# Transposing transfers with two row buffers in the expert stage, and the last weight quarters split between ScalarE and VectorE

## The chip, the cores and the metric

The kernel runs on one core of a Trainium2 chip. The metric is the device time of one execution in microseconds (us). The core has five engines, each with an instruction queue of its own that it works off in order: TensorE (PE, matmuls; PEld is its weight load), VectorE (DVE), ScalarE (ACT), GpSimd (POOL) and SyncE (SP, which here only issues transfers). Engines wait for each other on semaphores. A transfer that an engine issues runs on 16 shared DMA engines while the engine goes on.

## What is computed

Sixteen images of 256x256 pass through a wavelet transform with learned weights, an attention over 16 "splat" centres, a multi-head attention with 16 heads, and a mixture of eight experts of which each token takes two. The change touches the last part:

```python
m = _layernorm(x, ln2_g, ln2_b)
xt = m.reshape(-1, Dd)                                   # 4096 tokens of 256
probs = jax.nn.softmax(xt @ Wg, axis=-1)
wts, idx = jax.lax.top_k(probs, K)                       # K = 2 of 8 experts
wts = wts / jnp.sum(wts, axis=-1, keepdims=True)
h1 = jax.nn.gelu(jnp.einsum('td,edf->etf', xt, W1) + b1[:, None, :])
ye = jnp.einsum('etf,efd->etd', h1, W2) + b2[:, None, :]
sel = ye[idx, jnp.arange(T)[:, None], :]
return x + jnp.sum(wts[..., None] * sel, axis=1)
```

The kernel computes only the chosen experts.

## The kernel before

**Image stage.** `image_round(i)` (one on each engine) runs over rounds; in round i the engines work on several images at once: the second scores of image i, the first scores of image i+1, the front parts of images i+2 to i+4, and the ends of i-1 to i-3. Each engine's order in a round is written out by hand. On TensorE, `router_logits(i-3)` stands ahead of `context(i-1, 3)`, and `output_projection` follows.

The end of an image: VectorE's `residual` and `residual_stats`, GpSimd's `c_scales` (line 583), ScalarE's `expert_tokens` (line 832), which writes the normalised tokens `m`, GpSimd's `expert_inputs` (line 589), which multiplies by the gain (L592), adds the bias (L593) and stores a high and a low half, `mhl`, that SP's `store_mhl` writes to `m_rows` in HBM. TensorE turns `m` (`router_tokens`), ScalarE copies it (`router_tokens`, L840), TensorE computes the logits (`router_logits`), ScalarE copies those (L844).

Beside this the experts' weights are loaded and split. Image c brings one share: four quarters of 256 KB, n = 0, 1 of W1 and n = 2, 3 of W2. SP loads one into one of two buffers `wraw` (`load_weights`, line 433; it waits on `w_lo` for the buffer's last reader), ScalarE scales it by 64 (`scaled_weights`, L830, 0.63 us), and GpSimd rounds it to the high half and subtracts for the low half (`weights`, line 600, L614 and L619). In GpSimd's `image_round` the quarters 0 and 1 of image i-2 stand ahead of `expert_inputs(i-2)`, the quarters 2 and 3 behind it.

**Routing.** When the last logits are copied (`img_done_act`), VectorE begins a chain of small steps that chooses experts, ranks the tokens and builds two index lists: which token row belongs in each of 9984 slots, and where each result row goes.

**Expert stage.** The slots are worked off in NT = 39 tiles of 256, each of one expert. For a tile j:

- GpSimd's `gather(j)` (line 658) copies the tile's indices and issues two indirect transfers that bring 128 rows each from `m_rows` into `xg`: 256 high parts, 256 low parts and the two gate values. There is one `xg`, so it first waits for `xT_lo_ready`, that is for the copies of the tile before.
- TensorE's `turn(j)` (line 2057) transposes the high and low halves in eight operations into `px` and `py`; ScalarE's `rows_in` copies `px` to `xT_hi`, VectorE's `rows_in` (line 1543) forms the gates and copies `py` to `xT_lo`.
- TensorE's `up(j)` (line 2066): 48 matmuls into `big`; ScalarE's `hidden` applies the gelu; VectorE's `split(j)` (line 1535) makes the high and the low half of the result.
- TensorE's `down(j)` (line 2080): 48 matmuls into `acc`; VectorE's `rows_out(j)` scales by the gates and adds the bias; GpSimd's `scatter(j)` (line 665) adds the rows to the output in HBM by two indirect transfers. SP waits for these to land and hands the buffer `ys` back through `y_free`.

TensorE's order in the loop is `up(j+1)`, `turn(j+2)`, `down(j)`; GpSimd's is `gather(j+3)`, `scatter(j)`; VectorE's is `split(j)`, `rows_in(j+2)`, `rows_out(j)`. All are hardware loops over one tile.

## Time and profile before

| | us |
|---|---|
| median of 3 runs | 1092.79 (1088.64 to 1096.25) |
| the profiled execution | 1092.18 |
| its span, first to last instruction | 1090.4 |
| image stage, to the first step of the routing | 583.8 |
| routing, to the first gather | 50.8 |
| expert stage | 455.8 |

Busy shares over the span: TensorE 89%, VectorE 65%, ScalarE 48%, GpSimd 48%. A share over the span mixes the three stages; the rows below are taken from one stage each. In a row of the timeline the columns are start, length (us), engine, source line, operation, what is written and read, how many are merged in the row, and in brackets the idle time before it and what ended that.

### The profile page before, as it was taken

To read this page: it belongs to the slowest core of one execution; us is meant where nothing else is said; L and a number is where in the kernel's file an instruction comes from. 1 tells how busy PE (TensorE), PEld (TensorE's weight loads), DVE (VectorE), ACT (ScalarE), POOL (GpSimd) and SP (SyncE) were. 2 spreads that over 40 slices of the span, in tenths; PEclk is the share of its full clock that TensorE was granted. 3 is DMA by queue.
4 is the path that set the end of the run, shared out by engine and by line. 5 is a ranking of instruction groups with operands and counts; after the bars stand their busy time and mean duration, and the time that the engine had idled before them with its cause. 6 is when DMAs were issued, how large, how long until landed. Compare 5 with 4: busy or idle time off the path is not lost.

```text
span 1090.4 us, 25288 instructions
## 1 busy us (share of the span) xinstructions
PE 965.6 (89%) x7915; PEld 707.4 (65%) x7916; DVE 704.7 (65%) x1849; ACT 519.7 (48%) x1056; POOL 521.3 (48%) x624
## 2 busy tenths in 40 slices
PE   6999999999999999998851259999999999999994
PEld 5666555555555555554431248888888888888884
DVE  6988677777788878887634824454545454545452
ACT  4668565666677767766541223233333333333320
POOL 6011004445555555555684434555555555555543
PEclk9989898888899989998875569999999999999998
DMA  8001113333333333333235002222222312232320
GB/s 252 1 2 50 40 41 89 84 94 98 99 96 95 96 98 97 100 101 98 65 95 86 0 25 40 50 43 50 44 41 45 50 29 43 44 50 47 48 35 5
DMA packets 75869, 69.93 MB, mean 64 GB/s; under 512 B 22144, under 2 KB 68512, under 8 KB 75680
## 3 DMA queue, kind: packets, MB, share of 16 engines
q0 software_dynamic: 20240, 24.77, 14.2%
q1 hardware_dynamic: 54224, 43.64, 13.2%
q10 hardware_dynamic: 1344, 0.74, 0.3%
q8 instruction: 34, 0.56, 0.2%
q14 instruction: 27, 0.22, 0.1%
HBM read 35.00 MB, written 22.84 MB: 53 GB/s over the span
## 4 chain that ended last, share of the span: by engine, by line
PE 73%; DVE 15%; issue 5%; POOL 2%; ACT 2%; DMA 1%; ACTq 1%; POOLq 0%; DVEq 0%
PE big L2076 19%; PE acc L2086 19%; PE big L1764 6%; PE acc L1823 6%; DVE work L1269 4%; PE py L1757 3%; PE py L1735 3%; DVE work L1153 2%; PE acc L1735 2%; PE px L1705 2%; PE py L1835 2%; PE px L1713 1%; PE px L1697 1%; PE px L1682 1%; PE big L1658 1%
## 5 line engine op out<-in xcount | busy, mean ns | idle before, releaser
L1047 ACT ACTIVATE work<-big,work 128x256 f32<-128x256 f32 x312 | 122.4, 477 | 278.4 <-DVE work L1541 236.8
L2076 PE MATMUL big<-work,expert_w 128*128 128x256 f16 x1872 | 216.5, 274 | 3.2 <-ACT work L1040 2.1
L2086 PE MATMUL acc<-expert_w,work 128*128 x1872 | 212.2, 274 | 5.0 <-DVE work L1541 5.0
L1269 DVE TENSOR_REDUCE work<-big 128x4 f32<-128x1024 f32 x128 | 155.8, 1217 | 81.0 <-PE big L1764 80.8
L2076 PEld LDWEIGHTS big<-work,expert_w 128*128 x1872 | 183.0, 98 | 30.5 <-issue 3.6
L2086 PEld LDWEIGHTS acc<-expert_w,work 128*128 128x128 f16 x1872 | 182.3, 98 | 26.3 <-issue 5.2
L671 POOL DMA_INDIRECT out<-work,sidx x78 | 130.8, 1676 | 48.6 <-POOL sidx L668 33.6
L1764 PE MATMUL big<-work 64*128 64x256 f16 x1024 | 106.3, 295 | 17.3 <-DVE work L1269 12.7
L1562 DVE SCALAR_TENSOR_TENSOR work<-acc,work 128x256 f32<-128x256 f32 x78 | 34.2, 480 | 115.5 <-PE acc L2086 100.9
L663 POOL DMA_INDIRECT work<-m_rows,gidx x78 | 80.7, 1034 | 45.1 <-POOL gidx L660 33.3
L1541 DVE TENSOR_TENSOR work<-work 128x1024 bf16<-128x1024 f32 x78 | 95.6, 1226 | 2.7
L1764 PEld LDWEIGHTS big<-work 64*128 64x128 f16 x1024 | 31.3, 97 | 95.3 <-issue 64.1
L619 POOL TENSOR_TENSOR expert_w<-work,expert_w 128x512 bf16<-128x512 f32 x64 | 74.0, 1156 | 5.2
L825 ACT ACTIVATE expert_w<-big 128x1024 f32<-128x1024 f32 x64 | 65.3, 1020 | 14.7 <-PE big L1764 14.0
L579 POOL TENSOR_TENSOR work<-work,halfneg 128x4 f32<-128x4 f32 x16 | 16.2, 1015 | 114.7 <-DVE work L1257 114.7
L825 ACT ACTIVATE work<-big 128x1024 f32<-128x1024 f32 x64 | 65.1, 1018 | 9.7 <-PE big L1764 8.4
L614 POOL CAST expert_w<-work 128x512 f16<-128x512 f32 x64 | 39.0, 609 | 45.7 <-ACT work L830 28.9
L569 POOL TENSOR_TENSOR work<-work,halfneg 128x2 f32<-128x2 f32 x16 | 17.5, 1096 | 81.5 <-DVE work L1222 77.0
L753 ACT ACTIVATE expert_w<-expert_w,work 128x256 f32<-128x256 f32 x96 | 52.0, 592 | 3.8 <-POOL work L571 1.8
L1539 DVE CAST work<-work 128x1024 f16<-128x1024 f32 x78 | 53.5, 686 | 0.0
L668 POOL COPY sidx<-dst_idx 128x2 uint32 (+1 forms) x39 | 15.4, 395 | 79.3 <-DVE work L1562 79.3
L1547 DVE TENSOR_TENSOR work<-work 128x4 f32<-128x4 f32 x39 | 6.4, 165 | 67.7 <-PE py L2063 67.7
(318 smaller groups left out, 1661.5 us busy)
## 6 DMA issues: line engine op xcount, KB each, us to landing
work<-in_L_ffn_W SPq DMA_DIRECT2D x64, 256.0 KB, 2.9
work<-expert_w SPq DMA_DIRECT2D x96, 128.0 KB, 2.1
out<-expert_w SPq DMA_DIRECT2D x16, 256.0 KB, 2.2
out<-expert_w POOLq DMA_DIRECT2D x16, 256.0 KB, 4.9
m_rows<-work SPq DMA_DIRECT2D x16, 256.0 KB, 2.6
expert_w<-in_x SPq DMA_DIRECT2D x3, 1024.0 KB, 16.4
work<-m_rows,gidx POOLq DMA_INDIRECT x78, 2.9
out<-work,sidx POOLq DMA_INDIRECT x78, 3.9
```

The source lines that it names most:

```text
L619: g.tensor_tensor(lo[:, part_], raw, hi[:, part_], ALU.subtract).then_inc(w_lo.sem, 1)
L663: g.indirect_dma_start(xg[:, t, :].bitcast(U16), None, m_dram, bass.IndirectOffsetOnAxis(ap=gidx[:, t:t + 1], axis=0)).then_inc(x_in.sem, 16)
L671: g.indirect_dma_start(sums, bass.IndirectOffsetOnAxis(ap=sidx[:, t:t + 1], axis=0), ys[:, t, :], None, bounds_check=T - 1, oob_is_err=Fal ...
L825: s.activation(probs[u % 4].rearrange("p r c q -> p (r c q)"), big[:, 1, :], ACT.Exp, scale=float(DH) ** -0.5).then_inc(exp_done.sem, 1)
L1047: last = s.activation(hf[:, f, :], big[:, half, k * TT:(k + 1) * TT], ACT.Gelu_apprx_tanh, bias=b1e[:, bass.ds(e * FC + f, 1)], scale=1.0 ...
L1269: v.tensor_reduce(mx[:, :, :, u].rearrange("p c r -> p r c"), big[:, 0, :].rearrange("p (r c k) -> p r c k", r=2, c=NS), AX.X, ALU.max, ne ...
L1541: v.tensor_tensor(h_lo[:, sl], hf[:, sl], h_hi[:, sl], ALU.subtract).then_inc(split_done.sem, 1)
L1735: last = t_.matmul(dst[:, o * 256:(o + 1) * 256], w[:, c, o * P:(o + 1) * P], hhT[i % 3][:, c, :], start=(c == 0), stop=(c == NC - 1))
L1764: last = t_.matmul(dst[:, r * 512 + c * 256:r * 512 + (c + 1) * 256], x[rows, s, c * P:(c + 1) * P], y[rows, s, :], start=True, stop=True)
L1823: last = t_.matmul(acc[32 * j:32 * j + 32, n, :], vext[:, c, h, :], probs[(2 * n + j // 2) % 4][:, j % 2, c, :], start=(c == 0), stop=(c = ...
L2076: last = t_.matmul(dst, w[:, bass.ds(e * (NC * F) + (c * F + f * P), P)], x[:, c, :], start=(n == 0 and c == 0), stop=(n == 2 and c == NC ...
L2086: last = t_.matmul(acc[:, 2 * t, :], x[:, f, t * P:(t + 1) * P], w[:, bass.ds(e * (FC * D) + f * D, D)], start=(f == 0 and n == 0), stop=( ...
```

## The change

In the expert stage the eight transposes, the copies of `px` and `py` and their semaphores are removed. SP issues two transposing transfers for a tile instead, from the gathered rows straight into `xT`. `xg`, `xT` and the index buffer `gidx` exist twice, and the loops run over two tiles at a time, so that each buffer has a fixed place in the code. `gather(j)` waits for turn j-2 and for the gates of tile j-2, a turn for its rows and for `up(j-2)`. The waits on landed scatters, which SP handed on through `y_free`, are taken by GpSimd and VectorE themselves. VectorE's `rows_in` keeps the gates alone and moves one tile nearer: `rows_in(j+1)` stands where `rows_in(j+2)` stood.

In the image stage the last eight weight quarters (those of images 14 and 15, in the order `LAST_PARTS`) leave the rounds. SP loads them one after the other behind the store of image 13's tokens, six of them into old buffers of the scores' stacks and two into `wraw`. Of the six, ScalarE writes the high half straight from the raw values (`last_high`) and VectorE the low half in one operation (`last_low`); GpSimd does the last two, scaled by ScalarE, behind the tokens of image 15. The rounds end at image 15 on these four engines, and what followed is written out. In the diff below unchanged lines are left out, as are the new semaphores and the sizes of the old buffers.

```diff
+    LAST_PARTS = ((B - 2, 2), (B - 2, 3), (B - 2, 0), (B - 2, 1), (B - 1, 0), (B - 1, 1), (B - 1, 2), (B - 1, 3))
+    last_raw = [t[:, n:n + 512] for t in (kst_f[1], qst_f[1], kst_f[2]) for n in (0, 512)] + wraw
...
-    gidx, sidx = sb("gidx", [P, 2], U32), sb("sidx", [P, 2], U32)
+    gidx, sidx = [sb(f"gidx{u}", [P, 2], U32) for u in range(2)], sb("sidx", [P, 2], U32)
-    xg = v3(wk(2 * D + GW).bitcast(F16), 2)
+    wk(-at[0] % 8)
+    xT = [v3(wk(512).bitcast(U16), 4) for _ in range(2)]
+    xg = [v3(wk(2 * D + GW).bitcast(F16), 2) for _ in range(2)]
-    xT_hi = v3(wk(256).bitcast(F16), 2)
-    xT_lo = v3(wk(256).bitcast(BF16), 2)
+    xT_hi = [t[:, 0:NC, :].bitcast(F16) for t in xT]
+    xT_lo = [t[:, NC:2 * NC, :].bitcast(BF16) for t in xT]
...
+        def load_last(k):
+            c, n = LAST_PARTS[k]
+            if k < 6:
+                p_written.wait(sp, B - 3 + k // 4, 8)
+            else:
+                w_lo.wait(sp, B - 3, n + 1)
+            if n < 2:
+                sp.dma_start(last_raw[k], w1v[c][:, n * 512:(n + 1) * 512]).then_inc(last_ld[k], 16)
+            else:
+                sp.dma_start(last_raw[k].rearrange("p (q d) -> p q d", q=2), w2v[c][:, 2 * (n % 2):2 * (n % 2) + 2]).then_inc(last_ld[k], 16)
...
-            if is_image(c1):
+            if is_image(c1) and c1 < B - 2:
-        for i in range(FIRST_ROUND, LAST_ROUND + 1):
+        for i in range(FIRST_ROUND, B):
-        y_free.open(sp)
+        for k in range(8):
+            load_last(k)
+        store_mhl(B - 2)
+        store_mhl(B - 1)
...
-        with sp.Fori(0, NT) as j:
-            y_out.wait(sp, j, 2)
-            sp.sem_inc(y_free.sem, 1)
+        x_taken.open(sp)
+        def turn(j, r, u):
+            x_in[u].wait(sp, r, 2)
+            up_done.wait_before(sp, j - 1, 2, alone=passed_sp)
+            for t in range(2):
+                sp.dma_start_transpose(xT[u][:, :, t * P:(t + 1) * P], xg[u][:, t, 0:2 * D].bitcast(U16)).then_inc(xT_in.sem, 16)
+            xT_in.wait(sp, j, 2)
+            sp.sem_inc(x_taken.sem, 1)
+        turn(0, 0, 0)
+        turn(1, 0, 1)
+        with sp.Fori(0, (NT - 3) // 2) as r:
+            for u in range(2):
+                turn(r * 2 + u + 2, r + 1, u)
+        turn(NT - 1, (NT - 1) // 2, (NT - 1) % 2)
+        y_out.wait(sp, NT - 1, 2)
...
         def add_x4(i):
+            x4_stored.prior(pool, i, 1)
...
-        for i in range(FIRST_ROUND, LAST_ROUND + 1):
+        def last_weights(k):
+            c, n = LAST_PARTS[k]
+            part_ = slice(c * 1024 + (n % 2) * 512, c * 1024 + (n % 2 + 1) * 512)
+            pool.wait_ge(last_scaled, k - 5)
+            outp_psum.wait(pool, B - 1, 1)
+            x4_stored.wait(pool, c, 1)
+            m0_ready.wait(pool, c, 1)
+            g.tensor_copy(w2hi[:, part_], last_raw[k]).then_inc(last_pool, 1)
+            pool.wait_ge(last_pool, 2 * (k - 6) + 1)
+            g.tensor_tensor(w2lo[:, part_], last_raw[k], w2hi[:, part_], ALU.subtract).then_inc(last_pool, 1)
+        for i in range(FIRST_ROUND, B):
+        expert_inputs(B - 2)
+        add_x4(B - 1)
+        c_scales(B - 1)
+        expert_inputs(B - 1)
+        last_weights(6)
+        last_weights(7)
...
-        def gather(j):
-            xT_lo_ready.wait_before(pool, j, 1)
-            g.tensor_copy(gidx[:], src_idx[:, bass.ds(j * 2, 2)]).then_inc(src_ready.sem, 1)
+        def gather(j, u):
+            x_taken.wait_before(pool, j - 1, 1)
+            gates_ready.wait_before(pool, j - 1, 1)
+            g.tensor_copy(gidx[u][:], src_idx[:, bass.ds(j * 2, 2)]).then_inc(src_ready.sem, 1)
-                g.indirect_dma_start(xg[:, t, :].bitcast(U16), None, m_dram, bass.IndirectOffsetOnAxis(ap=gidx[:, t:t + 1], axis=0)).then_inc(x_in.sem, 16)
+                g.indirect_dma_start(xg[u][:, t, :].bitcast(U16), None, m_dram, bass.IndirectOffsetOnAxis(ap=gidx[u][:, t:t + 1], axis=0)).then_inc(x_in[u].sem, 16)
         def scatter(j):
-            y_free.wait_before(pool, j, 1)
+            if not (isinstance(j, int) and j == 0):
+                y_out.wait_before(pool, j, 0)
...
-            gather(j)
+            gather(j, j % 2)
-        with pool.Fori(0, NT - 3) as j:
-            gather(j + 3)
+        for j in range(2):
+            gather(j + 3, 1 - j)
+        with pool.Fori(0, (NT - 5) // 2) as r:
+            for u in range(2):
+                gather(r * 2 + u + 5, 1 - u)
+                scatter(r * 2 + u + 2)
...
-        for i in range(LAST_ROUND + 1):
+        def last_high(k):
+            c, n = LAST_PARTS[k]
+            part_ = slice(c * 1024 + (n % 2) * 512, c * 1024 + (n % 2 + 1) * 512)
+            act.wait_ge(last_ld[k], 16)
+            if n < 2:
+                pv_done.wait(act, B - 1, 4)
+            else:
+                h2_stored.wait(act, B - 1, 1)
+            s.activation((w1hi, w2hi)[n // 2][:, part_], last_raw[k], ACT.Copy, scale=WS).then_inc(last_hi, 1)
+        def last_scales(k):
+            act.wait_ge(last_ld[k], 16)
+            s.activation(last_raw[k], last_raw[k], ACT.Copy, scale=WS).then_inc(last_scaled, 1)
+        for i in range(B):
+        last_high(0)
+        last_high(1)
+        router_tokens(B - 3)
+        router_logits(B - 3)
+        for k in range(2, 6):
+            last_high(k)
+        expert_tokens(B - 1)
+        router_tokens(B - 2)
+        router_logits(B - 2)
+        last_scales(6)
+        last_scales(7)
+        router_tokens(B - 1)
+        router_logits(B - 1)
...
-        rows_in(0)
-        rows_in(1)
-            rows_in(j + 2)
...
-        for i in range(LAST_ROUND + 1):
+        def last_low(k):
+            c, n = LAST_PARTS[k]
+            part_ = slice(c * 1024 + (n % 2) * 512, c * 1024 + (n % 2 + 1) * 512)
+            dve.wait_ge(last_hi, k + 1)
+            if n >= 2:
+                x4_stored.wait(dve, c, 1)
+                m0_ready.wait(dve, c, 1)
+            hi, lo = ((w1hi, w1lo), (w2hi, w2lo))[n // 2]
+            v.scalar_tensor_tensor(lo[:, part_], last_raw[k], WS, hi[:, part_], ALU.mult, ALU.subtract).then_inc(last_lo, 1)
+        for i in range(B):
+        context(B - 1, 1)
+        residual(B - 1)
+        residual_stats(B - 1)
+        for k in range(6):
+            last_low(k)
...
-        def rows_in(j):
-            xT_psum.wait(dve, j, 1)
-            up_done.wait_before(dve, j, 2)
-            two = xg[:, :, 2 * D:2 * D + GW].bitcast(F32)
+        def rows_in(j, u):
+            xT_in.wait(dve, j, 2, alone=passed_dve)
+            two = xg[u][:, :, 2 * D:2 * D + GW].bitcast(F32)
-            v.tensor_reduce(gates[:, bass.ds(j * 2, 2)], gated, AX.X, ALU.add).then_inc(gate_chain.sem, 1)
-            gate_chain.wait(dve, j, 2)
-            v.tensor_copy(xT_lo.rearrange("p a b -> p (a b)"), py[:, 0:256].bitcast(BF16)).then_inc(xT_lo_ready.sem, 1)
+            v.tensor_reduce(gates[:, bass.ds(j * 2, 2)], gated, AX.X, ALU.add).then_inc(gates_ready.sem, 1)
         def rows_out(j, e):
+            gates_ready.wait(dve, j, 1)
-            y_free.wait_before(dve, j, 1)
+            if not (isinstance(j, int) and j == 0):
+                y_out.wait_before(dve, j, 0, alone=passed_dve)
-        rows_in(0)
-        rows_in(1)
-        with dve.Fori(0, NT - 2) as j:
+        def tile_out(j, e, u):
-            rows_in(j + 2)
-            rows_out(j, expert(dve, j))
-        for j in (NT - 2, NT - 1):
-            split(j, 0)
-            split(j, 1)
-            rows_out(j, expert(dve, j))
+            rows_in(j + 1, 1 - u)
+            rows_out(j, e)
+        rows_in(0, 0)
+        for j in range(2):
+            tile_out(j, expert(dve, j), j)
+        with dve.Fori(0, (NT - 5) // 2) as r:
+            for u in range(2):
+                tile_out(r * 2 + u + 2, expert(dve, r * 2 + u + 2), u)
+        for j in (NT - 3, NT - 2):
+            tile_out(j, expert(dve, j), j % 2)
+        split(NT - 1, 0)
+        split(NT - 1, 1)
+        rows_out(NT - 1, expert(dve, NT - 1))
...
-        def turn(j):
-            x_in.wait(pe, j, 2)
-            for c in range(NC):
-                for t in range(2):
-                    o = slice(c * 128 + t * 64, c * 128 + (t + 1) * 64)
-                    t_.transpose(px[:, o].bitcast(F16), xg[:, t, c * P:(c + 1) * P], ident16[:])
-                    last = t_.transpose(py[:, o].bitcast(BF16), xg[:, t, D + c * P:D + (c + 1) * P].bitcast(BF16), ident_bf[:])
-            xT_psum.sig(last)
-        def up(j, e):
-            xT_hi_ready.wait(pe, j, 1)
-            xT_lo_ready.wait(pe, j, 1)
+        def up(j, e, b):
+            xT_in.wait(pe, j, 2)
-                    for n, (w, x) in enumerate(((w1hi, xT_hi), (w1hi, xT_lo), (w1lo, xT_hi))):
+                    for n, (w, x) in enumerate(((w1hi, xT_hi[b]), (w1hi, xT_lo[b]), (w1lo, xT_hi[b]))):
...
-        turn(0)
-        up(0, expert(pe, 0))
-        turn(1)
-        with pe.Fori(0, NT - 2) as j:
-            up(j + 1, expert(pe, j + 1))
-            turn(j + 2)
+        up(0, expert(pe, 0), 0)
+        with pe.Fori(0, (NT - 3) // 2) as r:
+            for u in range(2):
+                j = r * 2 + u
+                up(j + 1, expert(pe, j + 1), 1 - u)
+                down(j, expert(pe, j))
+        for j in (NT - 3, NT - 2):
+            up(j + 1, expert(pe, j + 1), (j + 1) % 2)
-        up(NT - 1, expert(pe, NT - 1))
-        down(NT - 2, expert(pe, NT - 2))
```

## Rows read from the trace of the kernel before

**Rows 1.** Busy us (and count) of PE, PEld, DVE, ACT, POOL, then PEclk, DMA share, GB/s.
```profile
560.00:580.00 20.00, 4.69 (x18) 3.43 (x17) 2.38 (x7) 4.88 (x9) 17.61 (x21) 0.59 0.40 106
...
800.00:850.00 50.00, 50.00 (x477) 44.63 (x476) 25.08 (x50) 16.57 (x41) 27.87 (x28) 1.00 0.28 44
```

**Rows 2.** Chain that ended last, one tile: start, length in us, what.
```profile
828.43 5.31 PE big L2076 x48
833.74 0.06 PE px L2062
...
834.18 5.24 PE acc L2086 x48
839.42 5.31 PE big L2076 x48
```

**Rows 3.** Timeline of the same tile, GpSimd and VectorE.
```profile
833.05 1.58 POOL L671 DMA_INDIRECT out<-work,sidx  x1 [0.30 <-issue]
...
835.55 0.18 POOL L660 COPY gidx<-src_idx 128x2 uint32 x1 [0.92 <-DVE work L1551]
...
838.00 0.99 POOL L663 DMA_INDIRECT work<-m_rows,gidx  x1 [0.30 <-issue]
...
839.52 0.88 DVE L1562 SCALAR_TENSOR_TENSOR work<-acc,work 128x256 f32<-128x256 f32 x2 [2.74 <-PE acc L2086]
...
842.89 1.23 DVE L1541 TENSOR_TENSOR work<-work 128x1024 bf16<-128x1024 f32 x1
```

**Rows 4.** The page's queues (packets, MB, share) and issues (KB, us to landing).
```profile
q1 hardware_dynamic: 54224, 43.64, 13.2%
...
work<-in_L_ffn_W SPq DMA_DIRECT2D x64, 256.0 KB, 2.9
work<-expert_w SPq DMA_DIRECT2D x96, 128.0 KB, 2.1
...
work<-m_rows,gidx POOLq DMA_INDIRECT x78, 2.9
```

**Rows 5.** Transfers issued from 560 to 600 us: the load of b1.
```profile
work<-in_L_ffn_b SPq DMA_DIRECT2D x1, 32.0 KB, 9.1
```

**Rows 6.** Timeline of the start of the expert stage.
```profile
636.02 0.99 POOL L663 DMA_INDIRECT work<-m_rows,gidx  x1 [0.30 <-issue]
...
641.16 7.02 PE L2076 MATMUL big<-work,expert_w 128*128 128x256 f16 x48 [1.12 <-DVE work L1551]
...
646.95 3.03 ACT L1047 ACTIVATE work<-big,work 128x256 f32<-128x256 f32 x8
...
650.71 7.13 PE L2076 MATMUL big<-work,expert_w 128*128 128x256 f16 x48 [2.08 <-ACT work L1040]
```

**Rows 7.** Timeline of the end of the image stage.
```profile
549.58 0.37 SPq L431 DMA_DIRECT2D m_rows<-work  x1
...
553.24 0.56 ACT L840 COPY work<-py 128x512 f32<-128x512 f32 x1
...
564.30 0.15 DVE L1316 TENSOR_SCALAR work<-work 128x2 f32<-128x2 f32 x1
...
567.25 1.09 ACT L753 ACTIVATE work<-expert_w,work 128x256 f32<-128x256 f32 x2 [2.18 <-POOL work L587]
...
574.64 0.63 ACT L830 ACTIVATE work<-work 128x512 f32<-128x512 f32 x1 [2.29 <-DMA work<-in_L_ffn_W]
...
577.13 1.26 POOL L592 TENSOR_TENSOR work<-work,g2b 128x512 f32<-128x512 f32 x1
...
583.80 0.26 DVE L1436 CAST work<-work 128x128 f32<-128x128 int32 x1 [19.34 <-ACTq L1024]
```

**Rows 8.** Packets from 800 to 1000 us, all and those of the queue that carried any.
```profile
DMA packets 7056, 8.71 MB, mean 44 GB/s; under 512 B 2049, under 2 KB 5904, under 8 KB 7056
q0 software_dynamic: 7056, 8.71, 26.9%
```

More of the change, by code:

```diff
@@ L205, in build @@
     h_t = mT
-    qst = [v3(wk(1024).bitcast(F16), 8) for _ in range(3)]
-    kst = [v3(wk(1024).bitcast(F16), 8) for _ in range(3)]
+    qst_f = [wk(1024) for _ in range(3)]
+    kst_f = [wk(1024) for _ in range(3)]
+    qst, kst = ([v3(t.bitcast(F16), 8) for t in stack_] for stack_ in (qst_f, kst_f))
     vext = wk(1024).rearrange("p (c h e) -> p c h e", c=NS, h=H)
@@ L346, in build @@
     w_scaled = one("w_scaled", 4)
+    last_ld = [sem(f"last_ld{k}") for k in range(8)]
+    last_hi, last_lo, last_scaled, last_pool = sem("last_hi"), sem("last_lo"), sem("last_scaled"), sem("last_pool")
     front_chain, back_chain, c_chain = Chain(sem("front_chain"), 2), Chain(sem("back_chain"), 2), Chain(sem("c_chain"), 2)
@@ L1032, in _ @@
         act.wait_ge(route_done, 1)
-        for c in (xT_hi_ready, gelu_done):
-            c.open(act)
+        gelu_done.open(act)
         act.wait_ge(r_ld, 32)
-        def rows_in(j):
-            xT_psum.wait(act, j, 1)
-            up_done.wait_before(act, j, 2)
-            s.activation(xT_hi.rearrange("p a b -> p (a b)"), px[:, 0:256].bitcast(F16), ACT.Copy).then_inc(xT_hi_ready.sem, 1)
         def hidden_half(j, e, half):
@@ L1528, in _ @@
         dve.wait_ge(route_done, 1)
-        for c in (xT_lo_ready, split_done, y_ready, hi_chain, gate_chain, bias_ready):
+        for c in (gates_ready, split_done, y_ready, hi_chain, gate_chain, bias_ready):
             c.open(dve)
@@ L2036, in _ @@
         pe.sem_inc(img_done_pe, 1)
-        for c in (hot_used, xT_psum, up_done, down_done):
+        for c in (hot_used, up_done, down_done):
             c.open(pe)
```

8 lines of the change are left out of this document (3 added, 5 removed).

## The prediction, made before the changed kernel was run

> **What bounds the kernel now.** I read the busy time by stage first, then the chain of waits that ended last, then the timeline at the two places that the diff touches. The busy time [rows 1] shows two different kernels. From 800 to 850 us, inside the expert stage, TensorE is busy for all 50 us at a granted clock of 1.00, VectorE for half of it. From 560 to 580 us, at the end of the image stage, TensorE works 4.69 of 20 us at 0.59, and GpSimd 17.61 of 20: there GpSimd's queue is the bound. The two stages have to be priced apart.
>
> The chain in the expert stage [rows 2] is TensorE alone: 5.31 us for the 48 matmuls of `up`, 0.44 us for the 8 transposes of `turn` (833.74 to 834.18), 5.24 us for the 48 of `down`. A tile repeats every 839.42 - 828.43 = 10.99 us. Nothing else ends a wait there, so what is taken from TensorE is taken from the time, as long as no other chain comes within it.
>
> **The transposes leave TensorE.** `turn` goes for tiles 2 to 38 from this steady stretch: 37 x 0.44 = 16.3 us. The copies behind it, on ScalarE and VectorE, lie beside TensorE's matmuls and count nothing. With `turn` gone a tile is 5.31 + 5.24 = 10.55 us, if three covers hold.
>
> The first is `split`. `down(j)` needs it, and it runs behind `rows_out` of the tile before, which begins at 839.52 as that tile's `down` ends; `split` ends at 842.89 + 1.23 = 844.12 [rows 3], 4.7 us after the `down`, while `up` takes 5.31. So 0.6 us of cover is left once `turn` is gone. It is thin, but nothing new stands before `split`: `rows_in` is put behind it.
>
> The second is the new transfers, two for a tile on SP, which in this stage had only the waits on `y_out`. Call L the time from the gathered rows' landing to the landing of both transposing transfers. I place it in a schedule counted from the end of a `down`, say that of tile j-4 at 828.43. GpSimd's queue has the scatter of j-4 first: its second transfer ends at 833.05 + 1.58 = 834.63, 6.2 us after. Then the gather of j: 838.00 - 835.55 = 2.45 us from its copy to its second issue [rows 3], and 2.9 us to landing [rows 4]: 11.6 us. `up(j)` starts two tiles after that `down`, at 2 x 10.55 = 21.1 us. So L is hidden up to 9.5 us. The two row buffers give this: SP may start once `up(j-2)` is done, 5.3 us after the same `down`, so that wait is over before the rows land; and the gather of j waits for turn j-2, which `up(j-2)` needed anyway (the third cover). Above 9.5 TensorE starts to wait. SP handles one tile after the other, so above some 10.8 us (10.99 less 0.2 for its waits) the stage is slower than now.
>
> The trace holds no transposing transfer, so L is bounded by the nearest rows. Below: the plain 128 KB transfer from place to place on the chip lands in 2.1 us [rows 4], plus 0.4 for the second one's issue (as long as SP's issue at 549.58, [rows 7]): 2.5. Above: the load of b1, 32 KB in pieces of 4 bytes, takes 9.1 us [rows 5]; 256 KB at that rate would be 8 x 9.1 = 73 us. Between them it depends on the piece that one packet carries. The destination is cut into blocks of 128 columns, so a source row gives four pieces of 256 B: 512 packets for a transfer, 32 for each of 16 engines. A packet of SP's queue takes 0.132 x 16 x 1090 / 54224 us = 42 ns of an engine [rows 4], so 1.3 us for a transfer. I take that, the end nearer to the plain transfer, since the code names whole blocks and not elements: L = 2.1 + 2 x 1.3 + 0.4 = 5.1 us, a little over half of the cover.
>
> The table of the three ways to transpose (the Trainium skill, VectorE: DVE Perf Modes, "The three transpose paths") speaks against this: it gives 1.309 us for a 128x128 block moved this way, and a tile has eight such blocks. The estimate for L by it, if they follow one another, is 10.5 us and more, over the cover. The DMA page (the Trainium skill, DMA: Bandwidth & Descriptors, "Latency and other measured facts") gives 261 GB/s instead, an estimate of 1 us for the 256 KB beside its latency, and an L below mine. No row here decides between them.
>
> **The start of the stage.** Now the first rows land at 636.02 + 2.9 = 638.9, `up(0)` starts at 641.16, `up(1)` only at 650.71, because tile 1's rows are turned and copied only after `up(0)`; it ends at 657.84, 18.9 us after the landing [rows 6]. Afterwards: L, then `up(0)`, then `up(1)` as soon as half of the first gelus is done, 646.95 + 1.5 - 641.16 = 7.3 us after `up(0)` began, and 5.3 us for `up(1)`: 5.1 + 7.3 + 5.3 = 17.7. That is 1.2 us less; with L of 2.5 it is 3.8 less, with 9.5 it is 3.2 more.
>
> **The last weight quarters.** What starts the routing is VectorE's step at 583.80 [rows 7], behind the last image's logits. These follow GpSimd's first product on the tokens of image 15 at 577.13, 6.67 us earlier; but the statistics of that image were there at 564.45 and its normalised tokens at 567.25 + 1.09 = 568.34. The 8.8 us between are GpSimd's weight quarters and the loads and scalings between them, ahead in the same queue. The edit puts six of the last eight quarters on ScalarE and VectorE, with buffers of their own (old stacks), and two behind the tokens.
>
> I lay the new order out with the same durations. SP issues the first load at 549.95, right after the store of image 13's tokens; at 2.9 us it lands at 552.9 [rows 4, 7]. ScalarE then does, new, two halves of 0.63 us each (as one scaling) ahead of the copy of image 13's turned tokens, which moves from 553.24 to 554.7. Behind that copy stand TensorE's `router_logits(13)` and, in order, `context(15, 3)`, on which everything of image 15 hangs. So this wait adds 1.5 us to the path: statistics at 565.9, GpSimd's scales 1.0 later, tokens 568.1, and GpSimd's first product at 568.2, at once now. The same 6.67 us bring VectorE's first step to 574.9; 0.5 more for image 14's logits and two scalings, which now stand between in ScalarE's queue: 575.4. ScalarE's other four halves (2.5 us) fall before 561; VectorE's six low halves, under 1 us each, begin at 565.9 and end before 572; GpSimd's last two quarters run beside the routing, which needs GpSimd later. Gain 583.8 - 575.4 = 8.4; I take 8.0, since TensorE sits idle a little longer before image 15's context and may run it at the lower clock. Bounds: 10 if the two halves cost the chain nothing, 5 if the loads land 2 us later and the clock stays low. The routing itself only moves.
>
> **Sum.** The profiled execution took 1092.18 us (span 1090.4), 0.6 below the median of the runs, 1092.79. 1092.18 - 16.3 - 1.2 - 8.0 = 1066.7: 1067.
>
> **Rivals.**
> *Transfers too slow, the other side.* If the pieces are small, or the blocks go one by one, SP's turns set the pace from L = 10.8 on. At L = 12 a tile takes 12.2 us: 37 x 1.2 = 44 more, 6 more at the start, 8 less from the weights: 1134. For it: no row excludes it, and the b1 row shows how dear small pieces are. Against: the blocks of the code and the 42 ns. Between 9.5 and 10.8 the stage gains less than 16, and the time is 1070 to 1088. Chances 0.09 and 0.04.
> *The weights give nothing.* If the six loads, issued in one burst, hold ScalarE's queue for longer, with `context(15, 3)` behind it, or the two scalings delay the last copy, 8 becomes 0: 1075. Against: the first two halves need only the first two loads. Chance 0.12.
> *The longer loop fetches its code again.* TensorE's loop body grows from one tile's 16 + 192 instructions to two tiles' 384. From 800 to 1000 us all 7056 packets are those of the gathers and scatters [rows 8], none is an instruction's, so the present body stays in place. If the new one did not, 18 rounds at a load's 2.9 us are 52 us: 1119. Against: no row shows a loop that does it. Chance 0.03. The Trainium skill (Runtime: NRT & Kernel Launch, "Instruction fetch mechanics") says that a branch to a target outside the pages held stalls, but gives TensorE room for 2048 instructions; by that nothing is fetched again. No run here shows that limit.
>
> **Numbers.** Both parts as laid out: 0.72, and its time is the prediction. The low end is all three terms at their best, 16.3 + 3.8 + 10 = 30.1: 1062. The high end takes in the weights at nothing, 1075, and one more for the start: 1076. That holds 0.72 + 0.12, less a little for waits that I have not priced. A change of 1% (11 us) is about the least that a measurement of this kernel tells from none. Faster than 1081.9: 0.72 + 0.12 and some of the 0.04: 0.85. Slower than 1103.7: 0.09 + 0.03 = 0.12. Between: 0.03.
>
> **What would show it.** Right: a period near 10.55 us with TensorE busy throughout, a pair of transfers landing well under 9.5 us, the routing's first step near 576, and the first `up` some 5 us after the rows' landing. Wrong: gaps before `up` that a transfer ends, idle time before `down` that `split` ends (its 0.6 us of cover gone), instruction packets in every round of the loop, or the routing starting later than 580.

## The result, and the profile of the changed kernel

The changed kernel takes 1081.38 us (median of 6 runs, 1079.45 to 1083.50), the kernel before 1094.01 beside it (6 runs, 1088.34 to 1099.89): ratio 0.989, 95% interval 0.986 to 0.993. It gains about 13 us, where 26 were forecast, and the time lies 5 us above the range. Its profiled execution took 1079.45 us (span 1077.6), 12.8 less span than before.

The busy time by stage, as [rows 1] shows it for the kernel before:

```profile
560.00:580.00 20.00, 10.19 (x44) 7.25 (x36) 8.41 (x22) 5.72 (x12) 11.55 (x12) 0.59 0.22 45
800.00:850.00 50.00, 49.16 (x445) 42.78 (x443) 26.26 (x47) 15.67 (x40) 30.44 (x29) 1.00 0.42 67
```

In the image stage GpSimd fell from 17.61 to 11.55 us of 20: it is the bound there no more. In the expert stage TensorE, which was busy for all of the 50 us, now misses 0.84 of them. That small hole, with the overlap that is lost at each of its gaps, is most of the story. The chain of waits over two tiles (start, length, what) shows it:

```profile
829.59 5.24 PE big L2167 x48
834.83 0.10 issue
834.94 5.41 PE acc L2177 x48
840.35 5.24 PE big L2167 x48
845.59 0.21 issue
```

`turn` is gone, as in the plan, but ahead of each `down` there is now a gap, 0.10 and 0.21 us here, and the `down` behind a gap takes 5.41 instead of 5.24. Its matmuls are hardly slower. In the timeline every group of 48 takes 5.40 us from the start of its first matmul to the end of its last; the chain counts it from the end of the group before, and a first matmul that need not wait starts 0.16 us ahead of that end (840.19 for an `up` behind a `down` that ends at 840.35). Behind a gap this overlap is lost, and the group counts in full, 5.41 to 5.43. So a wait costs its gap and some 0.16 us more. The period is 10.75 and 10.88 in turns, where 10.55 was forecast and 10.99 was before [rows 2]. What ends the gaps is shown by the view of TensorE's waits from 660 to 1050 us, which lists only the longer ones, those of every second tile:

```profile
PE acc L2177 <- DVE work L1637: 3.6, 16, 0.3
```

L1637 is the last step of `split`. VectorE's timeline over the same two tiles:

```profile
829.91 0.88 DVE L1657 SCALAR_TENSOR_TENSOR work<-acc,work 128x256 f32<-128x256 f32 x2 [4.63 <-PE acc L2177]
830.83 0.69 DVE L1635 CAST work<-work 128x1024 f16<-128x1024 f32 x1
...
833.42 1.23 DVE L1637 TENSOR_TENSOR work<-work 128x1024 bf16<-128x1024 f32 x1
...
840.50 0.88 DVE L1657 SCALAR_TENSOR_TENSOR work<-acc,work 128x256 f32<-128x256 f32 x2 [4.47 <-PE acc L2177]
841.73 0.69 DVE L1635 CAST work<-work 128x1024 f16<-128x1024 f32 x1 [0.36 <-issue]
...
844.32 1.23 DVE L1637 TENSOR_TENSOR work<-work 128x1024 bf16<-128x1024 f32 x1
```

Read it against the chain. The `down` ends at 829.59, `rows_out` starts at 829.91, `split` ends at 833.42 + 1.23 = 834.65, 5.06 after the `down`; TensorE starts 0.29 later, at 834.94. In the next tile: 840.35, 840.50, 845.55 (5.20 after), 845.80. Between `rows_out` and the first step of `split` there are 0.04 us in the one tile and 0.36 "issue" in the other. What VectorE's sequencer does there stands under line 383, the load of the expert's number into a register (operation, count, shortest/median/longest ns, from 700 to 1040 us):

```profile
L383 DVEq TENSOR_LOAD <-tex x32: 300/303/317, 700.2 to 1035.5; - x32
L383 DVEq FUSED_REGOPS  x32: 190/190/190, 700.5 to 1035.8; - x32
L383 DVEq SEQ_ASSERT  x32: 23/23/23, 700.7 to 1036.0; - x32
L383 DVEq ALU_OP  x16: 45/45/45, 700.1 to 1024.7; - x16
```

Together 0.52 us for one tile and 0.56 for the next. The kernel before does the same load, but between `rows_in` and `rows_out`, where VectorE has time. In the change the call reads `tile_out(j, expert(dve, j), j)`: the argument is worked out before the function's first line, so the load now stands ahead of `split(j)`.

The new transfers. First the timeline of the start of the stage (compare [rows 6]): the second issue of the first gather, SP's first transfers, `up(0)`, whose wait the transfers end, and `up(1)`. The last three rows are queues from 660 to 1060 us (packets, MB, share of 16 engines):

```profile
631.08 0.99 POOL L719 DMA_INDIRECT work<-m_rows,gidx  x1 [0.30 <-issue]
...
633.97 6.94 SPq L527 DMA_TRANSPOSE work<-work  x4
...
638.38 7.24 PE L2167 MATMUL big<-work,expert_w 128*128 128x256 f16 x48 [12.07 <-DMA work<-work]
646.13 5.43 PE L2167 MATMUL big<-work,expert_w 128*128 128x256 f16 x48 [0.51 <-ACT work L1130]
...
q1 hardware_dynamic: 38080, 9.18, 11.6%
q8 instruction: 2, 0.03, 0.0%
q14 instruction: 1, 0.01, 0.0%
```

The rows land at 631.08 + 2.8 = 633.9, `up(0)` starts at 638.38: L is 4.5 us. No wait of TensorE in the steady stretch ends with a transfer, and three instruction packets in 400 us, all of them after 1030 us where the loops end, say that the longer loop stays in place.

The end of the image stage (compare [rows 7]):

```profile
550.70 0.37 SPq L438 DMA_DIRECT2D m_rows<-work  x1
...
556.01 0.63 ACT L1091 ACTIVATE expert_w<-work 128x512 f16<-128x512 f32 x1 [0.73 <-DMA work<-in_L_ffn_W]
...
556.55 0.57 ACT L901 COPY work<-py 128x512 f32<-128x512 f32 x1
557.17 1.88 PE L1954 MATMUL py<-wg,work 128*128 128x8 f32 x8 [3.87 <-ACT work L901]
...
568.80 3.69 DVE L1509 SCALAR_TENSOR_TENSOR expert_w<-work,expert_w 128x512 bf16<-128x512 f32 x6
569.15 0.91 POOL L621 TENSOR_TENSOR work<-work,halfneg 128x2 f32<-128x2 f32 x1
570.14 0.60 POOL L623 TENSOR_TENSOR work<-work 128x2 f32<-128x2 f32 x1
...
571.95 1.68 POOL L628 TENSOR_TENSOR work<-work,g2b 128x512 f32<-128x512 f32 x1 [1.20 <-ACT work L814]
...
579.03 0.26 DVE L1532 CAST work<-work 128x128 f32<-128x128 int32 x1 [6.53 <-ACTq L1113]
```

From SP's store of image 13's tokens to the routing's first step it is 579.03 - 550.70 = 28.33 us, where it was 583.80 - 549.58 = 34.22: 5.9 less, not 8. (The store itself comes 1.1 us later than in the execution before; the change adds no work ahead of it, and its time moved between 548.0 and 556.8 over the profiled executions below. So the stages are compared by stretches, each from its own start.)

Where the 12.8 us of span are, before against after: ahead of the store 1.1 longer; store to routing 5.9 shorter; routing to the first rows' landing 0.2 shorter; landing to the end of `up(1)` (646.13 + 5.43 = 651.56) 18.9 to 17.7, 1.2 shorter; from there to the end of `down(37)` 412.0 to 404.6, 7.4 shorter; the rest 0.9 longer. The forecast had 8.0, 1.2 and 16.3 for the three that matter. Nine of the missing microseconds are in the steady expert stage, two in the weights.

### The profile page after: what moved, and what is told of

The parts are those of the page before. It is cut to its first block, busy times and chain, and to the rows that moved or that the text cites. A ratio compares the mean times of both kernels' runs of the same rounds, so it can differ in the third digit from the quotient of the medians.

```text
span 1077.6 us, 24425 instructions
## 1 busy us (share of the span) xinstructions
PE 953.4 (88%) x7603; PEld 691.5 (64%) x7604; DVE 700.3 (65%) x1816; ACT 498.9 (46%) x1017; POOL 521.3 (48%) x612
## 4 chain that ended last, share of the span: by engine, by line
PE 73%; DVE 15%; issue 5%; ACT 2%; DMA 2%; POOL 1%; SPq 1%; POOLq 0%; DVEq 0%; ACTq 0%
PE acc L2177 20%; PE big L2167 18%; PE big L1865 6%; PE acc L1924 5%; DVE work L1349 4%; PE py L1858 4%; PE py L1836 3%; PE py L1936 2%; PE acc L1836 2%; PE px L1806 2%; DVE work L1233 2%; PE px L1814 1%; PE px L1798 1%; PE big L1752 1%; PE big L1759 1%
## 5 line engine op out<-in xcount | busy, mean ns | idle before, releaser
L2167 PE MATMUL big<-work,expert_w 128*128 128x256 f16 x1872 | 212.6, 274 | 12.6 <-DMA work<-work 12.1
L728 POOL DMA_INDIRECT out<-work,sidx x78 | 142.8, 1831 | 48.5 <-POOL sidx L725 33.6
L1637 DVE TENSOR_TENSOR work<-work 128x1024 bf16<-128x1024 f32 x78 | 95.6, 1225 | 2.7
L655 POOL TENSOR_TENSOR expert_w<-work,expert_w 128x512 bf16<-128x512 f32 x56 | 64.8, 1157 | 4.5
L650 POOL CAST expert_w<-work 128x512 f16<-128x512 f32 x56 | 34.2, 610 | 41.6 <-ACT work L891 27.4
L1924 PE MATMUL acc<-expert_w,work 128*32 128x256 f32 x512 | 46.9, 498 | 0.9 <-ACT work L876 0.9
```

The source lines that it names most:

```text
L655: g.tensor_tensor(lo[:, part_], raw, hi[:, part_], ALU.subtract).then_inc(w_lo.sem, 1)
L728: g.indirect_dma_start(sums, bass.IndirectOffsetOnAxis(ap=sidx[:, t:t + 1], axis=0), ys[:, t, :], None, bounds_check=T - 1, oob_is_err=Fal ...
L1637: v.tensor_tensor(h_lo[:, sl], hf[:, sl], h_hi[:, sl], ALU.subtract).then_inc(split_done.sem, 1)
L1924: last = t_.matmul(acc[32 * j:32 * j + 32, n, :], vext[:, c, h, :], probs[(2 * n + j // 2) % 4][:, j % 2, c, :], start=(c == 0), stop=(c = ...
L2167: last = t_.matmul(dst, w[:, bass.ds(e * (NC * F) + (c * F + f * P), P)], x[:, c, :], start=(n == 0 and c == 0), stop=(n == 2 and c == NC ...
```

## The experiments

The theory after the comparison: **the expert stage lost 9 us because the register load stands ahead of `split`.** Rivals: the transfers cost it (they share the DMA engines with gathers and scatters), or the loop of two tiles does. For the weights: the first two high halves hold ScalarE's queue until the second load lands, and with it everything of image 15.

**Each half alone.** The weight part of the diff on the kernel before, and the rest alone.

> The weight quarters alone, on the kernel before; the expert stage is that of before (period 10.99 us). My reading of the two traces puts 5.9 us of the gain here (routing's first step 583.8 before; in the changed kernel 579.03, where the work at 520 us was already 1.1 us later): 5 to 7 us less than before, ratio 0.9945, and the routing starts near 578. The rival, that the weights gain what I predicted and the expert stage lost it elsewhere, expects 8 us less and a start near 576.

> The transposing transfers and row buffers alone, with the weight quarters of before. If the two parts add up, this is 7 to 8 us below before, ratio 0.993, with a period of 10.82 us between two downs and the routing's start near 584 as before. If the parts disturb each other (loads, clock), it is below that by more than 3 us, or not below at all.

Measured: weights alone 1089.54 us (8 runs), ratio 0.994 [0.992, 0.997]; expert stage alone 1087.12 (7 runs), 0.993 [0.991, 0.995]; before 1094.13 (14 runs). The two gains, 4.6 and 7.0, make 11.6, which is the 12.6 of the change within their intervals of some 5 us, and the stage alone has the change's periods, 10.75 and 10.89. From the store of image 13's tokens to the routing it is 582.66 - 553.88 = 28.78 us with the weights alone and 584.88 - 550.81 = 34.07 with the stage alone (28.33 in the change, 34.22 before). The two parts do not disturb each other beyond what these runs can tell; each falls short by itself.

**The register load put back.** Nothing else is changed:

```diff
-        def tile_out(j, e, u):
+        def tile_out(j, u):
             split(j, 0)
             split(j, 1)
             rows_in(j + 1, 1 - u)
-            rows_out(j, e)
+            rows_out(j, expert(dve, j))
```

> The changed kernel, but VectorE loads the expert's number behind rows_in again, as in the kernel before, and not between rows_out and split. Theory (VectorE's chain from the end of down over rows_out and split to the next down is the bound): the 0.36 us of idle time before every second split goes, the period falls from 10.82 to about 10.65 on average, 36 tiles x 0.17 = 6 us less: 1075. Rival (the transfers or their traffic hold TensorE): no change, 1081.

Measured: 1068.38 us (4 runs, 1064.64 to 1071.26), ratio 0.976 [0.972, 0.980] to the kernel before: 13 us faster than the change, twice what I expected. The timelines of VectorE (the counterpart of the one above) and of TensorE:

```profile
836.17 0.88 DVE L1657 SCALAR_TENSOR_TENSOR work<-acc,work 128x256 f32<-128x256 f32 x2 [3.76 <-PE acc L2177]
836.97 0.68 DVE L1635 CAST work<-work 128x1024 f16<-128x1024 f32 x1
...
839.55 1.22 DVE L1637 TENSOR_TENSOR work<-work 128x1024 bf16<-128x1024 f32 x1
...
846.82 0.88 DVE L1657 SCALAR_TENSOR_TENSOR work<-acc,work 128x256 f32<-128x256 f32 x2 [3.61 <-PE acc L2177]
...
850.20 1.25 DVE L1637 TENSOR_TENSOR work<-work 128x1024 bf16<-128x1024 f32 x1
...
830.57 5.46 PE L2177 MATMUL acc<-expert_w,work 128*128 x48
835.87 5.40 PE L2167 MATMUL big<-work,expert_w 128*128 128x256 f16 x48
841.11 5.40 PE L2177 MATMUL acc<-expert_w,work 128*128 x48
846.35 5.40 PE L2167 MATMUL big<-work,expert_w 128*128 128x256 f16 x48
851.71 5.43 PE L2177 MATMUL acc<-expert_w,work 128*128 x48
```

`split` ends at 840.77, 4.74 us after the `down` (830.57 + 5.46 = 836.03): the 4.7 of the forecast. No gap is left in the chain, the period is 10.50 and 10.58 in turns from start to start (10.48 and 10.61 from end to end), and the stretch from the end of `up(1)` to the end of `down(37)` is 651.53 to 1046.80, 395.3 us, where the change took 404.6; the forecast was 412.0 - 16.3 = 395.7. Both rivals, the transfers and the loop of two tiles, are still in place here, so the register load is shown to be the cause of the shortfall in that stage. The 9.3 us are 0.25 for each of 37 tiles, about the 0.28 by which the load moved `split` on average; the spans of the two profiled executions differ by 9.9 us, and the rest of the 13 lies within the interval.

The cover is not whole even so. In the next tile `rows_out` begins 0.31 us after the `down` (846.51) instead of 0.14, `split` ends at 851.45, and `down` starts at 851.71, 0.26 later and only 0.04 ahead of the end of `up` (851.75), where without a wait it is 0.16 (841.11 and 841.27). So in every second tile `down` still waits for `split`, for some 0.1 us that no gap shows.

**More cover: `split` ahead.** Two buffers each for `h_hi` and `h_lo`, so that `split(j+1)` stands ahead of `rows_out(j)` and runs beside `down(j)`; the register load stays behind.

```diff
-            split(j, 0)
-            split(j, 1)
+            split(j + 1, 0, 1 - u)
+            split(j + 1, 1, 1 - u)
             rows_in(j + 1, 1 - u)
-            rows_out(j, e)
+            rows_out(j, expert(dve, j))
```

> The changed kernel with two buffers for the split halves, so that VectorE splits tile j+1 ahead of rows_out(j) and down(j+1) finds its halves ready. Theory (split is the bound): no idle time before down, a period of 5.31 + 5.24 = 10.55 us, 37 x 0.27 = 10 us less than the changed kernel: 1071. Rival (the transposing transfers, or their traffic in the DMA engines, hold TensorE): the period stays above 10.7 and idle time appears before up, ended by a transfer; 1079 or more.

Measured: 1061.89 us (4 runs, 1055.51 to 1063.55), ratio 0.969 [0.964, 0.974], the lowest median of all, and 9 us below what I expected. The period is 10.48 almost throughout, 5.24 for each 48 matmuls; that is the floor of this stage as it is cut, 0.07 below the 10.55 expected. The last `down` starts 6.57 us after the one before instead of 10.40, since its `split` no longer waits for that one's rows: 3.8 us at the end. It also takes 5.43 instead of 6.88: TensorE stood idle for 1.17 us ahead of it and not for 4.99, and the granted clock beside it is 1.00 where it was 0.76 in the mean. Neither was in my expectation.

**The transfers doubled.** On the kernel just shown, each transposing transfer is issued twice, the first time into a buffer that nobody reads.

> The kernel with two buffers for the split halves (period 10.48 us), with every transposing transfer issued twice, the first time into a buffer that nothing reads: four for a tile instead of two, 1.26 us of issue each, so that L, from the rows' landing to the last transfer's landing, grows from 4.5 to about 7 us. Theory (the transfers are hidden up to L = 9.4): the period stays 10.48 us, the start of the stage is 2.5 us later, 1062 + 2.5. Rival (the transfers or their packets hold TensorE, or SP's queue is near its limit): the period grows by 0.1 us or more, 4 us or more in all.

Measured: 1094.72 us (10 runs), ratio 1.002 [1.000, 1.004]; 33 us lost where I had expected some 2.5. The period alternates, mostly 10.5 to 10.8 and 11.6 to 11.9, and TensorE's waits and the chain name what is late:

```profile
PE big L2171 <- DMA work<-work: 20.8, 21, 1.8
...
840.76 3.88 DMA work<-m_rows,gidx
...
847.37 1.32 SPq L529
848.73 2.52 DMA work<-work
```

The chain runs through the gather's landing, SP's issues and the transfers' landing; further back it comes from VectorE's rows. Two explanations were left. Either four such transfers a tile are too many for SP's queue or for the DMA engines; or the gather starts too late in this order, since it waits for `rows_in(j+1)`, which now stands behind `split(j+1)`. In the kernel with `split` ahead the gather's first issue comes at 844.28, 10.3 us ahead of the `up` that needs it (854.57); with `split` in its old place at 843.35, 13.6 us ahead (856.97). The two rows, in this order:

```profile
844.28 1.17 POOL L719 DMA_INDIRECT work<-m_rows,gidx  x1 [0.86 <-POOL gidx L716]
...
843.35 1.04 POOL L719 DMA_INDIRECT work<-m_rows,gidx  x1 [0.85 <-POOL gidx L716]
```

Two more kernels tell them apart: the doubling in the old order (register load put back), and the doubling with `rows_in(j+1)` ahead of `split(j+1)`:

```diff
+            rows_in(j + 1, 1 - u)
             split(j + 1, 0, 1 - u)
             split(j + 1, 1, 1 - u)
-            rows_in(j + 1, 1 - u)
```

> The changed kernel with VectorE's load of the expert's number behind rows_in (as e_load_late) and each transposing transfer issued twice, so four per tile, the first of each pair into a buffer that nobody reads. Theory (the doubled transfers cost 33 us in e_double_ahead because the gather starts late there: in e_split_ahead its first issue comes 844.28, 10.2 us ahead of the `up` that needs it at about 854.5; in e_load_late it comes 843.35, 13.5 us ahead of 856.8): gather 2.4 of issue and 2.8 of landing, then four issues of 1.26 and 2.9 of landing, is 13.1 us, just inside 13.5, so the steady period stays 10.5 to 10.6 and the time is 1068 plus 2 to 4 for the start of the stage: 1070 to 1072. Rival (four transposing transfers per tile are too many for their queue or the DMA engines, whatever the order): the period alternates 10.5 and 11.8 as in e_double_ahead, 1098 to 1102.

> e_double_ahead with one step moved: rows_in(j+1), which frees the gather's buffer, stands ahead of split(j+1) instead of behind it. It does not need split(j+1); its data landed before up(j+1) began. Theory (the gather started too late in e_double_ahead): rows_in then follows the output of the tile before, some 7 us earlier (835.3 instead of 842.5 in e_split_ahead's times), the gather and four transfers have 17 us for their 13.1, the period goes back to 10.48 and the time to that of e_split_ahead plus 2 to 4 for the start: 1064 to 1066. Rival (queue or DMA engines too slow for four): period 11.3 in the mean, 1092 to 1096 as before.

> The same step moved without the doubling: e_split_ahead with rows_in(j+1) ahead of split(j+1). Theory (TensorE already runs from matmul to matmul there, 10.48 a tile): 1061 to 1063, no difference from e_split_ahead, only more cover for the transfers. Rival (the 10.48 still holds small waits for transfers, or split(j+1) made 0.5 us later by rows_in ahead of it costs again): 1056 or 1070.

Measured, beside the kernel before at 1094.02 (7 runs): doubled in the old order 1076.35 (ratio 0.984 [0.978, 0.989]), doubled with `rows_in` first 1066.34 (0.974 [0.968, 0.979]), `rows_in` first without doubling 1063.89 (0.973 [0.967, 0.980]). The late gather is the cause: with the one step moved, four transfers a tile cost 2.5 us instead of 33. TensorE's waits from 660 to 1040 us list one for a transfer there, where the same stretch had 19 with 19.6 us (21 with 20.8 up to 1060, above):

```profile
PE big L2171 <- DMA work<-work: 0.8, 1, 0.8
```

The doubled kernel in the old order missed its 1070 to 1072. No wait for a transfer is listed there either, but its periods are 10.61 throughout, where two transfers have 10.48 and 10.61 in turns, measured from end to end: `rows_out` begins 0.31 us after the `down` in every tile now, `split` ends 4.92 after it, and every `down` waits for it. Why `rows_out` is late there stays open. That is 37 times 0.07 us; its start of the stage took 23.3 us from the second issue of its first gather (628.35) to the end of `up(1)` (651.60), 2.8 more. Together they make 5.4 of the 8 us by which it is slower than the undoubled one; the rest is within its interval of 12 us. My guess for `rows_in` first, that the gather would come some 7 us earlier, was too high: it now queues behind the scatter on GpSimd and is issued at 836.26 for an `up` at 849.73, 13.5 us ahead. For the time that is enough.

**The first two high halves behind the router.** ScalarE copies image 13's turned tokens first; all six halves follow its logits.

```diff
-        last_high(0)
-        last_high(1)
         router_tokens(B - 3)
         router_logits(B - 3)
-        for k in range(2, 6):
+        for k in range(6):
             last_high(k)
```

> The changed kernel, but on ScalarE the first two high halves stand behind the logits of image 13, not ahead of its turned tokens. Theory (the halves' wait for the second load holds router_logits(13) and so context(15, 3) in TensorE's queue, and the longer idle time lets them run at the lower clock): the copy of image 13's tokens comes right after those of image 14, context(15, 3) starts 4.3 us after it began to turn image 13's tokens as before instead of 6.3, and from SP's store of image 13's tokens to the routing's first step it takes 28.3 - 3 = 25 us; 3 us less in all, 1078. Rival (the way behind the residual, GpSimd's scales and the two scalings, sets the start): still 28 us, 1081.

Measured: 1077.51 us (4 runs, 1076.91 to 1080.20), ratio 0.988 [0.982, 0.993]. That interval overlaps the change's own, so the time alone does not settle it; the timeline does:

```profile
551.53 0.37 SPq L438 DMA_DIRECT2D m_rows<-work  x1
...
555.21 0.56 ACT L901 COPY work<-py 128x512 f32<-128x512 f32 x1
...
555.82 1.06 PE L1952 MATMUL py<-wg,work 128*128 128x8 f32 x8 [1.70 <-ACT work L901]
...
576.90 0.27 DVE L1530 CAST work<-work 128x128 f32<-128x128 int32 x1 [6.53 <-ACTq L1111]
```

Store to routing is 25.37 us, 3.0 less than in the change and close to the expected 25. The copy stands 3.68 us behind the store, as before (553.24 - 549.58 = 3.66); the change has 5.85. The logits take 1.06 again instead of 1.88, at a granted clock of 1.00 instead of 0.50.

**The low halves later.** VectorE's six low halves wait for image 15's normalised tokens, so that GpSimd's scales (L621, L623) have no company.

```diff
+        m0_ready.wait(dve, B - 1, 1)
         for k in range(6):
             last_low(k)
```

> The changed kernel, but VectorE's six low halves wait until ScalarE has written the tokens of image 15. In the changed kernel GpSimd's two small steps at L621 and L623 took 0.91 and 0.60 us beside these low halves, against 0.72 and 0.19 before. Theory (GpSimd is held up while VectorE works on the low halves): the two take 0.72 and 0.19 again, and GpSimd's two products on the tokens, now beside the low halves, take 1.6 us and more each instead of 1.26; in all no gain. Rival (something else made them slow): they stay long, and the products take 1.26.

Measured, a single run: 1086.13 us. GpSimd's and VectorE's timeline:

```profile
575.10 0.71 POOL L621 TENSOR_TENSOR work<-work,halfneg 128x2 f32<-128x2 f32 x1
575.89 0.19 POOL L623 TENSOR_TENSOR work<-work 128x2 f32<-128x2 f32 x1
577.25 7.64 DVE L1509 SCALAR_TENSOR_TENSOR expert_w<-work,expert_w 128x512 bf16<-128x512 f32 x6 [2.24 <-ACT work L814]
577.29 1.78 POOL L628 TENSOR_TENSOR work<-work,g2b 128x512 f32<-128x512 f32 x1 [1.20 <-ACT work L814]
579.15 1.59 POOL L629 TENSOR_TENSOR work<-work,b2b 128x512 f32<-128x512 f32 x1
```

The scales are back at 0.71 and 0.19 (0.91 and 0.60 in the change), but the slowness moved: the products beside the low halves take 1.78 and 1.59 instead of the 1.26 that L592 takes in [rows 7], and the six low halves 7.64 instead of 3.69. In this one execution the two engines slow each other in these steps. Store to routing is 584.81 - 556.77 = 28.04, against 28.33: nothing gained that one execution could show.

**Both orders mended.** The later high halves together with `split` ahead, and together with the register load alone.

> Both repairs: two buffers for the split halves, and the first two high halves behind the logits of image 13. If the two add up: 1062 - 3 = 1059, with a period of 10.48 us and 25 us from the store of image 13's tokens to the routing's first step. If the earlier routing brings nothing: 1062.

> The changed kernel with two orders mended and no new buffer: VectorE's load of the expert's number behind rows_in (e_load_late, 1068.4) and the first two high halves behind router_logits(13) (e_high_late, routing 3.0 us earlier in its trace). Theory (the two act in different stages and add up): 1065 to 1066, routing's first step 25.4 us after the store of image 13's tokens. Rival (the earlier start of routing is given back): 1068 to 1069.

Measured: with `split` ahead 1062.00 (4 runs, 1053.96 to 1068.00; ratio 0.971 [0.964, 0.979]), with the register load alone 1067.77 (4 runs, 1061.81 to 1072.74; 0.973 [0.967, 0.979]). In the times nothing is added to the 1061.89 and 1068.38 without it. In the traces the parts are there: store to routing 25.5 us in both, and the expert stage takes what it takes without (400.4 us from the first `down` to the last with the register load alone, in both runs; 395.1 and 395.4 with `split` ahead). But the store itself comes at 555.00 and 556.72 in these two executions, at 548.40 and 550.70 in the kernel with `split` ahead and in the change. Whether the later high halves delay the image stage ahead of the store, or these executions were merely late, stays open: the changed code stands behind the store, and the four runs spread over 14 and 11 us. The other traces speak for the second: with the later high halves alone the store comes at 551.53, and the latest of all, 556.77, is in the kernel with the late low halves, which has the high halves where the change has them.

## Why the prediction was wrong

**The step that failed** is the first cover: 0.6 us for `split`, "nothing new stands before `split`: `rows_in` is put behind it". Something new did stand there, in the call's argument: the register load of the expert's number, 0.56 us of VectorE's sequencer, which put 0.12 us in one tile and 0.44 in the other between `rows_out` and `split` (against the kernel with the load put back). The diff showed it; I read it as the same work in the same place. The cover itself was also too large. I counted to the end of `split`, but TensorE starts 0.25 to 0.29 later, and without a wait it would start 0.16 ahead of the end of `up`; `rows_out` begins 0.14 or 0.31 after the `down` in turns instead of 0.10, so that `split` ends 4.74 or 4.92 after it; and `up` takes 5.24 in the chain where it took 5.31 with `turn` behind it. Without the load that leaves 5.24 - 0.16 - 4.74 - 0.27 = 0.07 us in the one tile and 0.11 too little in the other. With it no tile has any cover: the period is 10.48 plus a gap of 0.1 to 0.2 plus some 0.17 for the lost overlap: 10.75 and 10.88. I had named idle time before `down`, ended by `split`, as what would show me wrong, and gave that case no chance and no price. Over 37 tiles it cost 9 of the 16.3 us. The sum was near for the kernel that I thought I read: with the load put back it takes 1068.38, with 1067 forecast. That is luck in part: the mean period of 10.55 that I had forecast is there the mean of 10.48 and 10.61, an `up` shorter than I took and a wait in every second tile that I did not see, and the weights gave 2 us less.

**The weights** were mis-sized: 8.0 forecast, 5.9 measured, at the low end of the bounds (5 to 10), for the reason given there. I let the two high halves add 1.5 us ahead of image 13's copy; they added 2.2 (5.85 - 3.66), since the second load of the burst landed 4.37 us after its issue; I had priced a load at 2.9, and in the burst of eight the median is 4.8. Then the logits ran at a granted clock of 0.50, the lower of the two levels (1.2 and 2.4 GHz), after TensorE had stood idle for 3.87 us: 1.88 us, where it was 1.06 at 1.00 after 1.70. That is 3.0 instead of 1.5, and the context behind them ran longer too, 1.93 instead of 1.20 us. GpSimd's scales took 1.6 instead of 1.0 beside VectorE's low halves. From GpSimd's first product to the routing it is 579.03 - 571.95 = 7.1 us; 7.2 were forecast. The run with the high halves behind the router shows the first of these causes, the run with late low halves the last.

**What held.** The transfers: 5.1 forecast for L, 4.5 measured. q1 carries 38080 packets for 70 transfers, 544 each (512 + 32), and a packet takes 0.116 x 16 x 400 / 38080 us = 19.5 ns, half of the 42 that I took; each issue holds SP for 1.2 to 1.3 us, so the two follow one another by 1.3 and not by 0.4. The one error hides the other. The table in the Trainium skill (VectorE: DVE Perf Modes, "The three transpose paths"), from which I estimated 10.5 us for L with eight blocks one after the other, does not hold for these transfers taken so: the trace shows less than half, 4.5. The cover for L, 9.5 by my schedule, was loaded up to 6.8 us (rows landed at 631.15, `up(0)` at 637.93, in the old order with doubled transfers) without a wait; beyond that it wasn't tried. But the cover belongs to an order, not to the stage: with `split` ahead of `rows_in` the same doubling broke through it.

The start of the stage: 17.7 forecast from landing to the end of `up(1)`, 17.7 measured. The longer loop: no code is fetched again, no instruction packet from 660 to 1030 us; the Trainium skill (Runtime: NRT & Kernel Launch, "Instruction fetch mechanics") would have it so, and the trace agrees.

**The chances.** A gain of over 1% had 0.85 and the ratio is 0.989, so this came out barely as said, and the interval, 0.986 to 0.993, also holds gains of less. The range failed because its high end took in the weights at nothing, 1076, but nothing for the thinnest cover in the text.

## What to carry to other kernels

Where a wait is removed by less than a microsecond of cover, price everything that stands between the two ends of that cover, also what an engine's sequencer does without being busy: register loads, the signal to the next engine, and the overlap between two groups of matmuls that a wait takes away (0.16 us here). Read a diff for the place where an argument is evaluated, not only for the lines that issue work. And when an order is changed to gain cover in one chain, ask which buffer that order gives free later: here a gather that waited behind `split` ate the cover of the transfers.

## What the runs showed of the hardware

- A load of one number from on-chip memory into a register costs VectorE's queue 0.30 us, with its arithmetic and bounds assertion 0.52 to 0.56, and does not count as busy time.
- From the end of a VectorE step to the start of the matmul that waits for it: 0.25 to 0.29 us. Two groups of 48 matmuls that follow one another without a wait overlap by 0.16 us in the timeline (5.40 us each, 10.48 for two); behind a wait the overlap is lost.
- A transposing transfer of 128x512 two-byte values holds SP's queue for 1.25 us; behind two of them `up` starts 4.5 us after the rows' landing, behind four 6.8. With the gather 13.5 us ahead of its `up`, four in place of two held TensorE once, for 0.8 us, from 660 to 1040 us. With the gather later, 10.3 us ahead by the times of the undoubled kernel, they held it 19 times.
- Small GpSimd steps took up to three times as long (0.60 instead of 0.19 us) beside VectorE's low halves, and those twice as long (7.64 instead of 3.69) beside GpSimd's products. Why these steps and not others wasn't tried.
